# Repeating G for the experts with three bf16 products in place of one fp32 product

## The chip, the core and the metric

The program runs on one core of one Trainium2 chip. The time is device microseconds (us) of one execution; below, the median of several. Engines: PE is TensorE (matmul), PEld its weight loads, DVE is VectorE, ACT is ScalarE, POOL is GpSimd, SP is SyncE, which here only issues transfers.

## The reference, cut to what matters

```python
def _L0_cond_ref(x, A, B, adapter_ids):            # x: (8, 512, 2048), 64 adapters of rank 16
    Bx = jnp.einsum('bni,bri->bnr', x, B[adapter_ids])
    return jnp.einsum('bnr,bor->bno', Bx, A[adapter_ids]) * SCALING          # SCALING = 1

def _L0_ffn_ref(x, W_base, b_base, W_gate, A, B):  # 8 experts of rank 16, the best 2 kept
    result = jnp.einsum('bnd,od->bno', x, W_base) + b_base
    probs = jax.nn.softmax(jnp.einsum('bnd,ed->bne', x, W_gate), axis=-1)
    top_p, top_i = jax.lax.top_k(probs, 2)
    route_w = sum(one_hot(top_i) * top_p / sum(top_p))                        # shortened
    h = jnp.einsum('bnd,erd->bner', x, A)
    return result + jnp.einsum('bner,eor->bno', h * route_w[..., None], B)

x = x + _L0_ffn_ref(_L0_cond_ref(x, cond_A, cond_B, itok_B_4_50), W_base, b_base, W_gate, ffn_A, ffn_B)
```

## The kernel before, in words

The kernel never forms the large product of x and W. The first layer has rank 16 in each of the 8 batches, so everything behind it is folded into small matrices. With a, the 128 columns (8 batches by 16 ranks) of the gathered adapters A, it computes G = a W in four quarters of 512 outputs (q = 0 to 3), each the sum over 16 chunks of W's rows. For each batch and quarter it then needs a matrix M of 128 rows (8 experts by 16 ranks) and 512 columns: the batch's 16 rows of G repeated for each expert, plus the expert's own low-rank part. Per batch the work is: project x on the adapter (multiply_b), logits (multiply_head), routing on DVE, transpose of the routed values (turn_z), and 16 products with M (multiply_out), to whose result DVE adds bias and x (finish).

A *set* of M is one quarter q for four of the eight batches (g = 0 or 1): eight sets in the order of SETS (line 90), each made by multiply_m (lines 596 to 610). First it repeats G: four fp32 products of 32 rows (line 602), one for each strip of 32 partitions, into four PSUM banks, with fold_sb (zeros and ones, line 138) as weights and g_sb, G's copy in SBUF (line 134), as the moving operand. Then 16 products of 32 by 32 (line 607) add the low-rank part. ACT copies the four banks to m_sb (copy_m, line 399). An fp32 product stands in the trace as two records, so a set has 8 records of line 602 and 32 of line 607.

A chunk of W (1 MiB, multiply_w, line 593) is four fp32 products with 512 columns, 8 records. The ring for W has four slots: SP loads W(q, s), written here as quarter q and slot s, as soon as W(q-1, s) was used (load_w, line 243). A quarter of G adds up in one of two PSUM banks, g_ps[q % 2]; ACT copies it to g_sb (copy_g, line 388) and counts g_ready, which lets multiply_m(q, ...) run and frees the bank for quarter q + 2 (line 583). The banks g_ps also take outputs, and the set (3, 0) is made in both of them and in tok_ps and bx_ps (line 166).

The order of the work is written out by hand for each engine. PE's around the first sets is (lines 675 to 694): W(1,2), M(0,0), W(1,3), W(2,0), M(1,0), W(2,1), multiply_b(0), W(2,2), multiply_head(0), W(2,3), turn_z(0), W(3,0). Later: M(2,0) behind multiply_b(1), M(3,0) behind W(3,3) and four outputs of batch 2 (lines 715 to 722), and the four sets of g = 1 in pairs in the loops of batches 3 and 4 (lines 735 to 748). DVE's is: tables, the copies of the first logits (lines 479 to 491, for which line 672 on PE waits), then routing and finish in turn (lines 548 to 567). ACT's stands in lines 415 to 448, SP's in lines 241 to 326. POOL turns the bf16 table fold_raw into the fp32 table fold_sb (line 335), doubles the gathered B and issues most stores.

Of the kernel before, what the change touches and what calls it, by code (L numbers as in the profile page):

```python
# [6 lines left out]
BF16 = mybir.dt.bfloat16  # L7
# [5 lines left out]
P = 128  # L13
# [83 lines left out]
def adaln_ffn_kernel(nc, xT, ids, A, B, WT, bias, EgT, BeT, fold, spread, block8, rank_desc, ident, out):  # L97
    with ExitStack() as ctx:
        def sb(name, shape, dt=F32):
            return ctx.enter_context(nc.sbuf_tensor(name, shape, dt))  # L100
# [30 lines left out]
        b_sb = sb("b_sb", [P, B_SLOTS, CH, 2, RANK])  # L131
        be_sb = sb("be_sb", [P, DIM])
        warm_act = sb("warm_act", [P, 1])
        g_sb = sb("g_sb", [P, QUARTERS, QW])
        bias_sb = sb("bias_sb", [P, CH])
        ids_sb = sb("ids_sb", [1, BATCH], I32)
        fold_raw = sb("fold_raw", [P, ROUNDS, P], BF16)
        fold_sb = sb("fold_sb", [P, ROUNDS, P])
        mask_sb = sb("mask_sb", [P, 2, RANK])
        hd_sb = sb("hd_sb", [P, BATCH, 2, RANK])  # L140
        head_sb = sb("head_sb", [P, BATCH, HOLD])
# [56 lines left out]
        hd_ready = sem("hd_ready")  # L198
        head_done = sem("head_done")
        head_ready = sem("head_ready")  # L200
        g_ready = sem("g_ready")
        m_done = sem("m_done")
        m_ready = sem("m_ready")
# [124 lines left out]
        @block.gpsimd  # L328
        def _(pool):
            pool.wait_ge(ids_loaded, 16)  # L330
            for b, index in load_ids(pool, POOL_GATHERS):
                gather_a(pool, b, index, a_pooled)

            pool.wait_ge(consts_loaded, 16 * N_CONSTS)
            pool.tensor_copy(fold_sb[:, :, :], fold_raw[:, :, :]).then_inc(tables_ready, 1)

            for k in range(2):
                pool.tensor_copy(desc2[:, k, :], desc_raw[:, 0, :]).then_inc(desc_step, 1)
            pool.wait_ge(desc_step, 2)
            doubled = desc2.rearrange("p k e -> p (k e)")  # L340
            for s in range(STRIPS):
                pool.tensor_copy(desc_sb[:, s, :], doubled[:, EXPERTS - 2 * s:2 * EXPERTS - 2 * s]).then_inc(desc_step, 1)

            def double_b(b):
                slot = b % B_SLOTS
                pool.wait_ge(b_loaded[slot], 16 * (b // B_SLOTS + 1))
                if b >= B_SLOTS:
                    pool.wait_ge(bx_done, b - B_SLOTS + 1)
                pool.tensor_copy(b_sb[:, slot, :, :, :], b_raw[:, slot, :, :].unsqueeze(2).to_broadcast([P, CH, 2, RANK])).then_inc(b_ready, 1)  # L349

            for b in range(B_SLOTS + 1):
                double_b(b)
            stores = [0] * ALL_SLOTS
            for k, (b, q) in enumerate(STORE_ORDER[:-SP_STORES]):

                if k % QUARTERS == 0 and B_SLOTS < k // QUARTERS + 2 < BATCH:
                    double_b(k // QUARTERS + 2)
                slot = X_SLOT[b, q]
                pool.wait_ge(out_ready, OUT_NUMBER[b, (q + 1) * QC - 1] + 1)
                pool.dma_start(out[b, q], x_at[slot]).then_inc(x_stored[slot], 16)  # L360
                stores[slot] += 1
            for slot in range(ALL_SLOTS):
                pool.wait_ge(x_stored[slot], 16 * stores[slot])

        @block.scalar
        def _(act):
            act.wait_ge(ids_loaded, 16)
            for b, index in load_ids(act, ACT_GATHERS):
                gather_a(act, b, index, a_loaded)

            act.wait_ge(warm_ready, 1)
            act.activation(warm_act[:, :], z_sb[:, 0, 0, 0:1], ACT.Copy)

            act.wait_ge(a_first, 16)
            act.wait_ge(a_loaded, 16 * (BATCH - len(POOL_GATHERS) - 1))
            act.wait_ge(a_pooled, 16 * len(POOL_GATHERS))
            for s in (1, 3):
                pack_a(s * QC, (s + 1) * QC, lambda o, i: act.activation(o, i, ACT.Copy)).then_inc(a_act, 1)

            act.dma_start(spread_sb, spread).then_inc(consts_loaded, 16)  # L380
            act.dma_start(block8_sb, block8).then_inc(consts_loaded, 16)
            act.dma_start(ident_sb[:, :], ident).then_inc(ident_loaded, 16)
            act.dma_start(desc_raw, rank_desc).then_inc(consts_loaded, 16)
            act.dma_start(fold_raw[0:PARTS * QUAD, :, :], fold).then_inc(consts_loaded, 16)
            act.dma_start(fold_raw[PARTS * QUAD:P, :, :], fold[0:QUAD]).then_inc(consts_loaded, 16)
            act.dma_start(bias_sb[:, :], bias).then_inc(consts_loaded, 16)

            def copy_g(q):
                act.wait_ge(w_used, (q + 1) * QUARTERS)
                act.activation(g_sb[:, q, :], g_ps[q % 2][:, :], ACT.Copy).then_inc(g_ready, 1)  # L390

            def copy_m(q, g):
                n = SETS.index((q, g))
                act.wait_ge(m_done, n + 1)
                if g == 1 and q < len(RING):

                    act.wait_ge(x_stored[RING[q]], 16)
                for s in range(STRIPS):
                    act.activation(m_sb[:, g, q, s, :], m_bank[n][s][:, :], ACT.Copy).then_inc(m_ready, 1)  # L399

            def copy_bx(b):
                act.wait_ge(bx_done, b + 1)
                if b > 0:
                    act.wait_ge(hold_done, b)
                act.activation(bx_sb[:, :], bx_ps[:, :], ACT.Copy).then_inc(bx_ready, 1)  # L405

            def exp(b):
                act.wait_ge(shifted, b + 1)
                act.activation(exp_sb[:, :, :], shift_sb[:, :, :], ACT.Exp).then_inc(exp_ready, 1)

            def copy_zt(b):
                act.wait_ge(zt_done, b + 1)
                act.activation(zt_sb[:, b % Z_SLOTS, :], bx_ps[:, :], ACT.Copy).then_inc(zt_ready, 1)  # L413

            copy_g(0)
            copy_m(0, 0)
            copy_g(1)
            copy_m(1, 0)
            copy_bx(0)
            exp(0)  # L420
            copy_g(2)
            copy_zt(0)
            copy_bx(1)
            copy_m(2, 0)
            exp(1)
            copy_zt(1)
            copy_bx(2)
            exp(2)
            copy_zt(2)
            copy_g(3)  # L430
            copy_m(3, 0)
            copy_bx(3)
            exp(3)
            copy_zt(3)
            copy_bx(4)
            copy_m(0, 1)
            exp(4)
            copy_m(3, 1)
            copy_zt(4)
            copy_bx(5)  # L440
            copy_m(1, 1)
            exp(5)
            copy_m(2, 1)
            copy_zt(5)
            for b in range(6, BATCH):
                copy_bx(b)
                exp(b)
                copy_zt(b)

        @block.vector  # L450
        def _(dve):
# [23 lines left out]
            dve.wait_ge(desc_step, 3 + STRIPS)  # L475
            dve.tensor_scalar(ties[:, :, :, :], goes_first[:, :, :, :], -TIE, None, ALU.mult).then_inc(tables_ready, 1)

            dve.wait_ge(hl_done, 1)
            dve.tensor_copy(ht_sb, hl_ps[:, 0:P]).then_inc(ht_ready, 1)
            gates = [P, BATCH, EXPERTS]  # L480
# [2 lines left out]
                dve.scalar_tensor_tensor(out=heads_sb[:, :, at:at + EXPERTS], in0=hl_ps[:, P:EG].unsqueeze(1).to_broadcast(gates), scalar=0.5,  # L483
                                         in1=block8_sb[:, :, 0:1].to_broadcast(gates), op0=ALU.mult, op1=ALU.mult).then_inc(lg_ready, 1)
            dve.wait_ge(h_done, 1)
            dve.wait_ge(tables_ready, 2)
            dve.tensor_tensor(hd_sb[:, :, :, :],
                              h_ps.rearrange("p (b r) -> p b r", b=BATCH).unsqueeze(2).to_broadcast([P, BATCH, 2, RANK]),
                              mask_sb[:, :, :].unsqueeze(1).to_broadcast([P, BATCH, 2, RANK]), ALU.mult).then_inc(hd_ready, 1)
# [55 lines left out]
                    dve.scalar_tensor_tensor(out=x, in0=out_bank[OUT_BANK[n]][:, :], scalar=bias_sb[:, c:c + 1], in1=x,  # L545
                                             op0=ALU.add, op1=ALU.add).then_inc(out_ready, 1)

            dve.wait_ge(tables_ready, 3)
            routing(0)
            finish(0, 0, 8)  # L550
            routing(1)
            finish(0, 8, 12)
            finish(1, 0, 5)
            routing(2)
            finish(1, 5, 12)
            finish(2, 0, 8)
            finish(0, 12, 16)
            finish(1, 12, 16)
# [16 lines left out]
        def _(pe):  # L575
# [20 lines left out]
            def multiply_m(q, g):  # L596
                n = SETS.index((q, g))
                pe.wait_ge(g_ready, q + 1)
                part = slice(q * QW, (q + 1) * QW)
                for s in range(STRIPS):  # L600
                    rows = slice(s * QUAD, (s + 1) * QUAD)
                    pe.matmul(m_bank[n][s][:, :], fold_sb[rows, g, :], g_sb[rows, q, :], start=True, stop=False)  # L602
                for s in range(STRIPS):
                    for i in range(STRIPS):
                        rows = slice(i * QUAD, (i + 1) * QUAD)
                        j = (i + s) % STRIPS
                        mm = pe.matmul(m_bank[n][s][j * QUAD:(j + 1) * QUAD, :],  # L607
                                       hd_sb[rows, ROUNDS * s + g, :, :].rearrange("p e r -> p (e r)"), be_sb[rows, part],
                                       start=False, stop=True)
                mm.then_inc(m_done, 1)  # L610
# [68 lines left out]
            multiply_m(0, 0)  # L679
            multiply_w(1, 3)  # L680
            multiply_w(2, 0)
            set_copied(0, 0)
            multiply_m(1, 0)
            multiply_w(2, 1)
            multiply_b(0)
            multiply_w(2, 2)
            pe.wait_ge(head_ready, 1 + ROUNDS)
# [118 lines left out]
```

## Time and profile before

| | before |
|---|---|
| median of 3 runs | 246.86 us (246.39 to 247.22) |
| the profiled execution | 247.85 us |
| its span, first to last instruction | 246.2 us |
| PE busy | 237.9 us, 97% of the span |
| DVE, ACT, POOL busy | 123.0, 32.8 and 22.6 us |
| moved by the DMA engines | 88.57 MB, 360 GB/s over the span |

The profiled execution is 1.65 us longer than its span. The records of matmuls have modelled ends that overlap the next record, so the distance from one start to the next, not a record's length, tells what a matmul costs.

### The profile page before, as it was taken

The numbers are of one execution on the slowest core, as the hardware profiler recorded it, in microseconds if no ns is written. First come the engines' busy times: TensorE is split into PE (matmuls) and PEld (weight loads), VectorE is DVE, ScalarE is ACT, GpSimd is POOL, SyncE is SP. The second block draws the span as 40 slices with busy tenths as digits, with TensorE's granted clock in tenths as the row PEclk, the third lists the DMA queues.
The fourth block names the chain that finished last, engine by engine and source line by source line (L and its number), as shares of the span: only waits on it lengthen the run. The fifth ranks groups of instructions, "written<-read, shape, count | busy, mean of one in ns | idle before, by whom it ended". The sixth has DMA issues, their size and how long they took to land.

```text
span 246.2 us, 2878 instructions
## 1 busy us (share of the span) xinstructions
PE 237.9 (97%) x1107; PEld 102.0 (41%) x1107; DVE 123.0 (50%) x252; ACT 32.8 (13%) x64; POOL 22.6 (9%) x49
## 2 busy tenths in 40 slices
PE   7999999999999999999999999899989999999993
PEld 3433653333543444444343533343334344344441
DVE  0100040000536273395583980986198669659984
ACT  1300002230200400101300104300430010010000
POOL 2000020000001000100020030012001201101000
PEclk9999999999999999999999999999999999999999
DMA  5999999999999999989999999967887994833996
GB/s 204 359 402 418 416 422 418 419 422 415 421 420 423 423 419 386 426 334 307 381 346 421 425 421 428 383 284 285 328 329 298 331 391 174 362 149 165 383 390 259
DMA packets 15680, 88.57 MB, mean 360 GB/s; under 512 B 2162, under 2 KB 4594, under 8 KB 5682
## 3 DMA queue, kind: packets, MB, share of 16 engines
q1 hardware_dynamic: 10226, 58.14, 59.2%
q0 software_dynamic: 4128, 29.62, 29.5%
q10 hardware_dynamic: 1312, 0.62, 0.9%
q8 instruction: 9, 0.15, 0.2%
q14 instruction: 5, 0.04, 0.0%
HBM read 54.82 MB, written 33.55 MB: 359 GB/s over the span
## 4 chain that ended last, share of the span: by engine, by line
PE 84%; DMA 12%; SPq 1%; ACT 0%; DVE 0%; issue 0%; DVEq 0%
PE out_ps L652 32%; PE g_ps L593 17%; PE g_ps L652 14%; DMA m_sb<-WT 10%; PE bx_ps L621 10%; PE out_ps L607 3%; PE out_ps L602 3%; PE tok_ps L629 3%; PE tok_ps L667 2%; PE bx_ps L635 1%; DMA m_sb<-A 1%; SPq L221 1%; ACT m_sb L399 0%; DMA ids_sb<-ids 0%; PE g_ps L602 0%; PE g_ps L607 0%
## 5 line engine op out<-in xcount | busy, mean ns | idle before, releaser
L652 PE MATMUL out_ps<-zt_sb,m_sb 128*128 128x512 f32 x176 | 82.2, 599 | 1.6 <-ACT m_sb L399 1.6
L545 DVE SCALAR_TENSOR_TENSOR x_sb<-out_ps,bias_sb,x_sb 128x512 f32<-128x512 f32 x78 | 57.3, 748 | 28.6 <-PE out_ps L652 23.6
L593 PE MATMUL g_ps<-m_sb,a_sb 128*128 128x512 f32 x128 | 57.8, 598 | 0.9 <-DMA m_sb<-WT 0.9
L652 PEld LDWEIGHTS out_ps<-zt_sb,m_sb 128*128 128x128 f32 x176 | 32.2, 190 | 42.9 <-issue 36.7
L652 PE MATMUL g_ps<-zt_sb,m_sb 128*128 128x512 f32 x78 | 37.4, 594 | 0.0
L593 PEld LDWEIGHTS g_ps<-m_sb,a_sb 128*128 128x128 f32 x128 | 23.5, 190 | 30.2 <-issue 27.0
L545 DVE SCALAR_TENSOR_TENSOR x_sb<-g_ps,bias_sb,x_sb 128x512 f32<-128x512 f32 x33 | 24.4, 748 | 10.0 <-PE g_ps L652 7.7
L621 PE MATMUL bx_ps<-x_sb,b_sb 128*32 128x512 f32 x224 | 26.0, 595 | 0.0
L360 POOL DMA_DIRECT2D out<-x_sb x24 | 12.8, 532 | 105.5 <-DVE x_sb L545 105.5
L652 PEld LDWEIGHTS g_ps<-zt_sb,m_sb 128*128 128x128 f32 x78 | 14.6, 190 | 17.2 <-issue 15.5
L399 ACT ACTIVATE m_sb<-out_ps 128x512 f32<-128x512 f32 x28 | 14.5, 603 | 28.5 <-PE out_ps L607 28.5
L517 DVE TENSOR_REDUCE top<-tok_ps 128x4 f32<-128x32 f32 x8 | 1.5, 189 | 32.2 <-PE tok_ps L629 32.0
L405 ACT ACTIVATE bx_sb<-bx_ps 128x512 f32<-128x512 f32 x8 | 4.8, 597 | 76.1 <-PE bx_ps L621 76.1
L621 PEld LDWEIGHTS bx_ps<-x_sb,b_sb 128*32 128x32 f32 x224 | 6.6, 109 | 17.9 <-issue 17.9
L462 DVE TENSOR_SCALAR m_sb<-m_sb 128x128 f32<-128x128 f32 x1 | 0.2, 228 | 20.1 <-DMA bias_sb<-bias 20.1
L629 PEld LDWEIGHTS tok_ps<-head_sb,bx_sb 128*128 128x128 f32 x64 | 8.1, 191 | 4.9 <-issue 3.0
L413 ACT ACTIVATE zt_sb<-bx_ps 128x512 f32<-128x512 f32 x8 | 4.8, 597 | 40.4 <-PE bx_ps L635 40.4
L579 PE MATMUL out_ps<-z_sb 128*128 128x512 f32 x14 | 8.6, 780 | 1.6 <-DVE z_sb L453 1.6
L349 POOL COPY b_sb<-b_raw 128x512 f32<-128x512 f32 x8 | 4.9, 617 | 39.2 <-DMA b_raw<-B 39.2
L607 PE MATMUL out_ps<-be_sb,hd_sb 32*32 32x512 f32 x224 | 8.1, 599 | 0.0
L629 PE MATMUL tok_ps<-head_sb,bx_sb 128*128 128x24 f32 x64 | 8.1, 264 | 0.0
L602 PE MATMUL out_ps<-g_sb,fold_sb 32*128 32x512 f32 x56 | 8.0, 640 | 0.0
(75 smaller groups left out, 96.6 us busy)
## 6 DMA issues: line engine op xcount, KB each, us to landing
x_sb<-xT SPq DMA_DIRECT2D x28, 1024.0 KB, 12.4
out<-x_sb POOLq DMA_DIRECT2D x24, 1024.0 KB, 9.0
m_sb<-WT SPq DMA_DIRECT2D x16, 1024.0 KB, 13.3
out<-x_sb SPq DMA_DIRECT2D x7, 512.0 KB, 4.0
m_sb<-xT SPq DMA_DIRECT2D x3, 1024.0 KB, 14.7
out<-m_sb POOLq DMA_DIRECT2D x3, 1024.0 KB, 8.4
m_sb<-EgT SPq DMA_DIRECT2D x1, 1088.0 KB, 13.6
be_sb<-BeT SPq DMA_DIRECT2D x1, 1024.0 KB, 11.7
```

The costliest lines, as they stand in the source:

```text
L349: pool.tensor_copy(b_sb[:, slot, :, :, :], b_raw[:, slot, :, :].unsqueeze(2).to_broadcast([P, CH, 2, RANK])).then_inc(b_ready, 1)
L360: pool.dma_start(out[b, q], x_at[slot]).then_inc(x_stored[slot], 16)
L399: act.activation(m_sb[:, g, q, s, :], m_bank[n][s][:, :], ACT.Copy).then_inc(m_ready, 1)
L545: dve.scalar_tensor_tensor(out=x, in0=out_bank[OUT_BANK[n]][:, :], scalar=bias_sb[:, c:c + 1], in1=x, op0=ALU.add, op1=ALU.add).then_inc(o ...
L579: pe.matmul(out_ps[0][:, :], warm[:, 0:P], warm, start=True, stop=True)
L593: mm = pe.matmul(g_ps[q % 2][:, :], a_sb[:, c, :, :].rearrange("p b r -> p (b r)"), w_ring[:, s, i, :], start=(c == 0), stop=(c == CH - 1))
L602: pe.matmul(m_bank[n][s][:, :], fold_sb[rows, g, :], g_sb[rows, q, :], start=True, stop=False)
L607: mm = pe.matmul(m_bank[n][s][j * QUAD:(j + 1) * QUAD, :], hd_sb[rows, ROUNDS * s + g, :, :].rearrange("p e r -> p (e r)"), be_sb[rows, part],
L621: mm = pe.matmul(bx_ps[QUAD * j:QUAD * (j + 1), :], pair, x_chunk(b, c), start=(c < STRIPS), stop=(c >= CH - STRIPS))
L629: mm = pe.matmul(hold_ps[:, t, :], bx_sb[:, t * P:(t + 1) * P], head_sb[:, place(b), :], start=True, stop=True)
L652: pe.matmul(out_bank[OUT_BANK[n]][:, :], m_sb[:, b // STRIPS, c // QC, b % STRIPS, (c % QC) * P:(c % QC + 1) * P], zt_sb[:, b % Z_SLOTS, : ...
L667: mm = pe.matmul(hl_ps, a_sb[:, c, :, :].rearrange("p b r -> p (b r)"), eg_sb[:, c, :], start=(c == 0), stop=(c == CH - 1))
```

## The change

G is split into three bf16 parts whose sum is G: the high part is G rounded, the middle part what remains rounded, the third what then remains. ACT rounds the first two from PSUM (high_g, middle_g), DVE subtracts (split_g): first in place in PSUM, then into the third part. The products with the table of zeros and ones then take the three parts one behind the other, with the bf16 table itself as weights, so POOL's conversion and fold_sb are gone. The parts of quarter 3 lie in the last slot of W's ring, which is free by then. multiply_w(2, 1) moves ahead of multiply_m(1, 0).

```diff
-        g_sb = sb("g_sb", [P, QUARTERS, QW])
+        g_first = sb("g_first", [P, QUARTERS - 1, PARTS, QW], BF16)
+        g_last = w_ring[:, QUARTERS - 1, :, :].rearrange("p s n -> p (s n)").bitcast(BF16)[:, 0:PARTS * QW].rearrange("p (k n) -> p k n", k=PARTS)
+        g_parts = [g_first[:, q, :, :] for q in range(QUARTERS - 1)] + [g_last]
-        fold_sb = sb("fold_sb", [P, ROUNDS, P])
...
-            pool.tensor_copy(fold_sb[:, :, :], fold_raw[:, :, :]).then_inc(tables_ready, 1)
...
-            def copy_g(q):
+            def high_g(q):
                 act.wait_ge(w_used, (q + 1) * QUARTERS)
-                act.activation(g_sb[:, q, :], g_ps[q % 2][:, :], ACT.Copy).then_inc(g_ready, 1)
+                act.activation(g_parts[q][:, 0, :], g_ps[q % 2][:, :], ACT.Copy).then_inc(g_high, 1)
+
+            def middle_g(q):
+                act.wait_ge(g_rest, q + 1)
+                act.activation(g_parts[q][:, 1, :], g_ps[q % 2][:, :], ACT.Copy).then_inc(g_middle, 1)
...
-            copy_g(2)
+            high_g(2)
             copy_zt(0)
+            middle_g(2)
             copy_bx(1)
...
-            copy_g(3)
+            high_g(3)
+            middle_g(3)
             copy_m(3, 0)
...
+            def split_g(q):
+                whole = g_ps[q % 2][:, :]
+                dve.wait_ge(g_high, q + 1)
+                dve.tensor_tensor(whole, whole, g_parts[q][:, 0, :], ALU.subtract).then_inc(g_rest, 1)
+                dve.wait_ge(g_middle, q + 1)
+                dve.tensor_tensor(g_parts[q][:, 2, :], whole, g_parts[q][:, 1, :], ALU.subtract).then_inc(g_ready, 1)
+
+            split_g(0)
             dve.wait_ge(hl_done, 1)
...
+            split_g(1)
             routing(0)
+            split_g(2)
             finish(0, 0, 8)
...
             finish(1, 5, 12)
+            split_g(3)
             finish(2, 0, 8)
...
-                for s in range(STRIPS):
-                    rows = slice(s * QUAD, (s + 1) * QUAD)
-                    pe.matmul(m_bank[n][s][:, :], fold_sb[rows, g, :], g_sb[rows, q, :], start=True, stop=False)
+                for k in range(PARTS):
+                    for s in range(STRIPS):
+                        rows = slice(s * QUAD, (s + 1) * QUAD)
+                        pe.matmul(m_bank[n][s][:, :], fold_raw[rows, g, :], g_parts[q][rows, k, :], start=(k == 0), stop=False)
...
             multiply_w(2, 0)
+            multiply_w(2, 1)
             set_copied(0, 0)
             multiply_m(1, 0)
-            multiply_w(2, 1)
             multiply_b(0)
```

For quarters 0 and 1 high_g and middle_g stand one behind the other where copy_g stood. DVE's two waits on tables_ready count one less.

## Rows read from the trace of the kernel before

**Rows 1.** The page: busy time of the engines; PE's granted clock in 40 slices.

```profile
PE 237.9 (97%) x1107; PEld 102.0 (41%) x1107; DVE 123.0 (50%) x252; ACT 32.8 (13%) x64; POOL 22.6 (9%) x49
...
PEclk9999999999999999999999999999999999999999
```

**Rows 2.** Busy time by stretch: us, PE, PEld, DVE, ACT, POOL (records), clock, DMA share, GB/s.

```profile
48.65:66.88 18.23, 17.85 (x108) 7.25 (x108) 3.29 (x13) 3.80 (x8) 0.61 (x1) 1.00 1.02 420
...
92.00:145.00 53.00, 53.00 (x223) 22.47 (x222) 33.39 (x65) 5.82 (x12) 6.78 (x13) 1.00 0.97 382
145.00:182.00 37.00, 35.36 (x284) 13.24 (x283) 20.65 (x44) 9.68 (x20) 3.66 (x7) 1.00 0.87 350
```

**Rows 3.** The chain that ended last, in order of time: start us, us, what.

```profile
39.40 1.07 PE out_ps L602 x8
...
48.65 18.23 DMA m_sb<-WT
...
81.12 1.07 PE out_ps L602 x8
...
114.18 3.43 PE out_ps L652 x8
...
156.53 0.61 ACT m_sb L399
...
178.44 1.07 PE out_ps L602 x8
```

**Rows 4.** Timeline of the set (3, 0), PEld and PE: start us, us.

```profile
117.54 0.19 PEld L602 LDWEIGHTS g_ps<-g_sb,fold_sb 32*128 32x128 f32 x2 [0.76 <-DVE x_sb L545]
117.54 0.70 PE L602 MATMUL g_ps<-g_sb,fold_sb 32*128 32x512 f32 x2
...
117.65 0.19 PEld L602 LDWEIGHTS g_ps<-g_sb,fold_sb 32*128 32x128 f32 x2
...
118.07 0.59 PE L602 MATMUL g_ps<-g_sb,fold_sb 32*128 32x512 f32 x2
...
118.61 0.66 PE L607 MATMUL g_ps<-be_sb,hd_sb 32*32 32x512 f32 x8
```

**Rows 5.** Timeline from 35 to 55 us, SP's queue and PE.

```profile
35.45 0.33 SPq L246 DMA_DIRECT2D m_sb<-WT  x1
...
48.55 1.14 PE L602 MATMUL out_ps<-g_sb,fold_sb 32*128 32x512 f32 x8
...
50.71 3.70 PE L593 MATMUL g_ps<-m_sb,a_sb 128*128 128x512 f32 x8
...
54.34 3.64 PE L621 MATMUL bx_ps<-x_sb,b_sb 128*32 128x512 f32 x32
```

**Rows 6.** Transfers by line: the W issued at 35.45, and at 48.65 (last: us to landing).

```profile
m_sb<-WT SPq DMA_DIRECT2D x1, 1024.0 KB, 13.7
...
m_sb<-WT SPq DMA_DIRECT2D x1, 1024.0 KB, 18.2
```

**Rows 7.** Timeline around the end of turn_z(0) and the start of W(3,0).

```profile
65.77 0.73 PE L635 MATMUL bx_ps<-ident_sb,z_sb 128*128 128x128 f32 x4
...
67.01 3.67 PE L593 MATMUL g_ps<-m_sb,a_sb 128*128 128x512 f32 x8 [0.51 <-DMA m_sb<-WT]
```

**Rows 8.** Groups of instructions: shape xcount | busy us, mean ns | idle before.

```profile
L545 DVE SCALAR_TENSOR_TENSOR x_sb<-out_ps,bias_sb,x_sb 128x512 f32<-128x512 f32 x78 | 57.3, 748 | 28.6 <-PE out_ps L652 23.6
...
L390 ACT ACTIVATE g_sb<-g_ps 128x512 f32<-128x512 f32 x4 | 2.4, 597 | 21.2 <-PE g_ps L593 21.2
```

**Rows 9.** Timeline around 32 to 35 us: DVE's tables, PE's wait for the first logits.

```profile
32.36 0.29 DVE L476 TENSOR_SCALAR ties<-apart 128x256 f32<-128x256 f32 x1
...
34.83 0.14 PEld L672 LDWEIGHTS bx_ps<-ident_sb,m_sb 128*128 128x128 f32 x1 [0.24 <-issue]
```

**Rows 10.** Timeline behind W(3,3): the last copy of G, and DVE's next outputs.

```profile
114.22 0.60 ACT L390 ACTIVATE g_sb<-g_ps 128x512 f32<-128x512 f32 x1 [2.84 <-PE g_ps L593]
...
115.08 3.33 DVE L545 SCALAR_TENSOR_TENSOR x_sb<-out_ps,bias_sb,x_sb 128x512 f32<-128x512 f32 x4 [2.86 <-PE out_ps L652]
```

More of the change, by code:

```diff
@@ L200, in adaln_ffn_kernel @@
         head_ready = sem("head_ready")
+        g_high = sem("g_high")
+        g_rest = sem("g_rest")
+        g_middle = sem("g_middle")
         g_ready = sem("g_ready")
@@ L413, in copy_zt @@
                 act.activation(zt_sb[:, b % Z_SLOTS, :], bx_ps[:, :], ACT.Copy).then_inc(zt_ready, 1)
-            copy_g(0)
+            high_g(0)
+            middle_g(0)
             copy_m(0, 0)
-            copy_g(1)
+            high_g(1)
+            middle_g(1)
             copy_m(1, 0)
@@ L485, in _ @@
             dve.wait_ge(h_done, 1)
-            dve.wait_ge(tables_ready, 2)
+            dve.wait_ge(tables_ready, 1)
             dve.tensor_tensor(hd_sb[:, :, :, :],
@@ L546, in finish @@
                                              op0=ALU.add, op1=ALU.add).then_inc(out_ready, 1)
-            dve.wait_ge(tables_ready, 3)
+            dve.wait_ge(tables_ready, 2)
+            split_g(1)
             routing(0)
+            split_g(2)
             finish(0, 0, 8)
```

## The prediction

> **What bounds the kernel now.** I read the page first: PE is busy for 237.9 of 246.2 us at the full clock [rows 1]. Then the chain of waits in order of time: nearly all of it is PE, and the one long piece that is not is a transfer of W from 48.65 to 66.88 us [rows 3]. The table by stretch tells the two stages apart [rows 2]. Up to 66.88 the DMA engines are full (share 1.02, 420 GB/s) although PE is busy too (17.85 of 18.23 us). Between 92 and 145 PE has no gap (53.00 of 53.00), and the DMA share falls to 0.97 and then 0.87. So what PE saves before 67 us meets a transfer, and what it saves after 67 us goes to the end. At the seam, PE asks for W(3,0) and waits 0.51 us for it [rows 7].
>
> **One set of M.** Matmul records start 3.43 / 8 = 0.429 us apart (at 114.18 [rows 3]), which at 2.4 GHz is two cycles for each of 512 columns, and an fp32 product is two such records. The four strips of a set run side by side, since two records of each take 1.07 us together [rows 3]: 2 x 0.427 and 0.22 us of change between shapes. The change replaces two records per strip by three bf16 records. No row shows a bf16 product. I take one cycle for each column, 512 / 2.4 GHz = 0.213 us, an estimate: three parts need 3 x 0.213 + 0.22 = 0.86 us, **0.21 us less per set**. The bounds: a part can't be shorter than a weight load stands apart from the next, 0.11 us (117.54 and 117.65 [rows 4]), which gives 0.33 + 0.22 = 0.55, a gain of 0.52; and if a bf16 record took as long as an fp32 record, 3 x 0.427 + 0.22 = 1.50, a loss of 0.43. I choose 0.213 because an fp32 record of 512 columns takes just two cycles a column, which fits two narrow passes. The Trainium skill, "TensorE: Matmul & The Clock Gate", section "Wait — 56ns, not 53.3ns?", gives 215.7 ns from start to start for 512 columns in bf16; by it the gain per set would be 0.21 as well, and no run here shows it yet.
>
> Every part brings its own weight load, for the same 32 rows as the part before it. It is hidden if it fits under a pass. In the set (3, 0) the second loads start at 117.65 and end at 117.84, while the first matmuls of the same strips run until the next ones start at 118.07 [rows 4]. So a load of 0.19 us overlaps its own strip's matmul, and it would just fit under 0.213. The Trainium skill says otherwise in the same page, "Part 3: Packing small matmuls — row/col tiling", "The mechanism": a weight load overlaps running matmuls only when it goes to other rows. By that rule the loads of parts two and three come on top; rival 1 gives that time. For fp32 the trace contradicts it (0.19 us of load inside 0.53 us between starts).
>
> **The first two sets.** M(0,0) saves 0.21, and W(1,3), W(2,0) follow earlier. W(2,1) now comes directly behind W(2,0), so PE asks for it at 48.55 - 0.21 = 48.3, where before it asked at 50.71 [rows 5]. Its transfer is issued at 35.45, before anything the change touches on PE, and lands 13.7 us later, at 49.15 [rows 5, 6]. **New wait: about 0.9 us.** Behind it: W(2,1) runs from 49.25; W(2,1) took 54.34 - 50.71 = 3.63, so M(1,0) starts at 52.88; it took 50.71 - 48.55 = 2.16 and takes 1.95; multiply_b(0) starts at 54.83 in place of 54.34, **0.49 us late**. Head, W(2,2), W(2,3) and turn_z(0) shift with it. turn_z(0) ends for the next matmul at 65.77 + 0.73 - 0.17 (a record ends some 0.17 after the next may start) = 66.33, then at 66.82. W(3,0) is issued a little earlier, but lands where the bytes ahead of it in SP's queue put it, at 66.88 (48.65 + 18.2 [rows 6]), because that queue is never empty in this stretch. So W(3,0) starts at 67.0 before and after: **the first two sets and the moved chunk sum to 0**, and the margin is 0.2 us. W(2,1) is free 1.7 us earlier, so SP issues the load of W(3,1) and what stands behind it in SP's queue earlier; the engines are full, so they only queue longer.
>
> **The other six sets** lie in the stage that PE bounds: (2,0) at 81.12, (3,0) at 117.54 and four up to 178.44 [rows 3, 4]. **6 x 0.21 = 1.28 us.** In the two pairs of g = 1, ACT's first copy of the second set ends on the path (0.61 us at 156.53 [rows 3], and once more later); it starts when the set is done, so it moves along and is neither saved nor lengthened.
>
> **The split** costs two copies of 0.60 on ACT and two subtractions on DVE per quarter. Subtractions in PSUM are not in the trace; the nearest row is finish, 512 columns with one operand in PSUM, 0.75 us [rows 8]. Below that, 512 columns can hardly take less than the copy's 0.60; above, reading and writing the same bank could double it to 1.5. I take 0.75: G is ready 0.60 + 0.75 + 0.60 + 0.75 and four hand-overs of some 0.05 = 2.9 us after its last product, where it was 0.6.
> - Quarter 0: DVE is busy with its tables until 32.65 [rows 9]. The high part is long there; the rest of the split ends at 34.8 at the latest (0.45 earlier, since POOL drops its conversion ahead of those tables). The logits' copies queue behind it, and PE wants them at 34.83 [rows 9]. That costs PE 0 to 0.4 us, covered by the 0.9 us of waiting for W(2,1); without that cover it would be 0.4.
> - Quarter 1: ready some 2.9 us behind W(1,3), at 48; M(1,0) now starts at 52.88. Nothing. This is also what moving W(2,1) hides: in the old place, at 48.3, it would be close.
> - Quarter 2: ready at 69.4, copy_zt(0) between its copies included; the outputs that take its bank come four products behind W(3,0), at 74. Nothing.
> - Quarter 3: the tight one. ACT starts at 114.22 [rows 10], so the parts are there at 117.1, and PE wants them at 117.54 [rows 4]. Slack 0.4; nothing. DVE, which waits in between, does its outputs of batch 2 two us later than 115.08; it makes up for it during M(3,0), and the banks they free are wanted from 119.7 on, one each 0.86 us.
>
> **Sum.** 0 - 1.28 + 0 = -1.28 us on the profiled execution's 247.85 us: 246.57. That execution is 0.99 above the median of the runs; from the median, 246.86 - 1.28 = **245.6 us**.
>
> **The rivals.**
> 1. *The loads of the next part don't hide* (slower). Place: line 602 on PE, parts two and three on the same rows. Then a part is 0.18 + 0.213 = 0.39, a set 3 x 0.39 + 0.22 = 1.40, 0.33 more than now. Six sets: +1.98; the chain at the front ends 1.03 late in place of 0.49, so W(3,0) starts 0.37 later. +2.35: **249.2 us**. It turns slower where a part costs more than 0.427 x 2 / 3 = 0.285. Against it: rows 4. For it: the pass is only 0.03 longer than the load. Chance 0.14.
> 2. *The last split is late* (no change). If subtractions in PSUM take 1.5, quarter 3's chain is 4.4 us, the parts come at 118.6, and M(3,0) waits 1.1 us: -0.2, **246.7 us**. It decides from 0.95 per subtraction on. Nothing in the trace speaks for a doubling, nothing excludes it. Chance 0.16.
> 3. *The front counts as well*. If W(3,0) came earlier than it did here, the 0.42 us of the first two sets would count too: -1.7, **245.2 us**. Against it: share 1.02 and the wait at 67.01. Chance 0.10.
>
> **How the numbers follow.** The forecast has 0.60; measured, it falls between 245.0 and 246.4, given that three runs of before spread by 0.8 us. About 0.3% (0.74 us) is what a measurement of this kernel can tell from no change. Of the forecast's 0.60 some 0.07 fall within that; with rival 2 that is 0.23 for the same, forecast and rival 3 leave 0.63 for faster, rival 1 gives 0.14 for slower. The range takes forecast, rivals 2 and 3: 244.9 to 247.1, and leaves out rival 1.
>
> **What would show it.** Line 602's twelve records take 0.86 us per set in the chain, and their loads lie inside the matmuls. PE waits some 0.9 us for W at 48.3, W(3,0) starts at 67.0 again, and from there each set brings the end nearer by 0.21. M(3,0) starts without a wait on DVE. Wrong would be: a set of 1.0 us or more, a wait for DVE ahead of M(3,0), or a W(3,0) that starts later than 67.2.

## The result and the profile after

The changed kernel takes 244.01 us (median of 10 runs, 243.7 to 245.87) against 247.05 (10 runs, 246.13 to 248.73): ratio 0.9882, interval 0.9854 to 0.9909, some 2.9 us. The forecast was 1.28 us, and the time lies below the stated range. The sign was right, the size was not: the price of a set was wrong, and so was the reading that the front gives nothing. Executions more than 1.5% above the fastest of their kernel are left out of every comparison.

The profiled execution took 244.06 us, its span 242.4, 3.8 less than the span read before. The page of the changed kernel, busy time of the engines and PE's granted clock:

```profile
span 242.4 us, 2953 instructions
...
PE 235.0 (97%) x1139; PEld 101.5 (42%) x1139; DVE 127.9 (53%) x260; ACT 35.1 (14%) x68; POOL 22.2 (9%) x48
...
PEclk9999999999999999999999999999999999999999
```

Against [rows 1] PE has 2.9 us less to do, DVE 4.9 more and ACT 2.3 more, which holds PE up at one place only, the first logits (see e8). Now the chain that ended last of the changed kernel, in order of time (start us, us, what), which answers to [rows 3]; line 628 repeats G, line 633 adds the low-rank products, line 618 is W:

```profile
39.16 0.76 PE out_ps L628 x12
39.92 1.07 PE out_ps L633 x32
40.99 10.50 PE g_ps L618 x24
51.49 0.76 PE out_ps L628 x12
52.25 1.07 PE out_ps L633 x32
...
65.35 3.44 PE g_ps L618 x8
...
79.23 0.76 PE out_ps L628 x12
...
174.95 0.76 PE out_ps L628 x12
```

Two things to see. A repeat of G takes 0.76 us where it took 1.07, and the low-rank products behind it 1.07 where they took 1.09 (from 2.16 for both, [rows 5]): 0.33 us per set, not 0.21. And the long piece of W's transfer is gone from the chain: W(1,3), W(2,0) and W(2,1) run as one block of 24 records, with no wait for W(2,1), and W(3,0) starts at 65.19 in place of 67.01 [rows 7].

That splits the 3.8 us of the two spans at the start of W(3,0):

| | before | after | difference |
|---|---|---|---|
| to the start of W(3,0) | 67.0 | 65.2 | -1.8 |
| from there to the end of the span | 179.2 | 177.2 | -2.0 |

Behind W(3,0) stand six sets, and 6 x 0.33 = 2.0 accounts for all of it. What is to be explained is the front. The transfers show why PE doesn't wait there: in the view of DMA issues of the changed kernel, the W issued at 34.75 (W(2,1)) and the one issued at 48.09 (W(3,0)), last number the time to landing:

```profile
m_sb<-WT SPq DMA_DIRECT2D x1, 1024.0 KB, 11.9
...
m_sb<-WT SPq DMA_DIRECT2D x1, 1024.0 KB, 16.5
```

They land at 46.65 and 64.59, where in the execution read before they landed at 49.15 and 66.85 [rows 6]. The lead already shows between 6 and 14 us, where nothing of the change has run. Busy time by stretch of the kernel before and then of the changed one (last two columns: DMA share, GB/s):

```profile
6.00:10.00 4.00, 4.00 (x10) 1.82 (x9) 0.66 (x3) 1.53 (x4) 0.00 (x0) 1.00 1.04 348
10.00:14.00 4.00, 3.61 (x9) 1.33 (x7) 0.37 (x2) 0.49 (x1) 0.00 (x0) 1.00 0.96 382
```

```profile
6.00:10.00 4.00, 4.00 (x10) 1.85 (x9) 0.55 (x2) 1.43 (x4) 0.00 (x0) 1.00 1.08 398
10.00:14.00 4.00, 4.00 (x10) 1.72 (x10) 0.47 (x2) 0.59 (x2) 0.00 (x0) 1.00 1.01 411
```

348 and 382 GB/s against 398 and 411: 0.32 MB less in these 8 us, which at 420 GB/s is 0.75 us of the 2.3; where the rest arises I did not follow. The first question for experiments: is that late front a property of the kernel before, or of the one execution that I read?

### The profile page after: what moved, and what is told of

Read it like the earlier page. It is cut to its first block, busy times and chain, and to the rows that moved or that the text cites. A ratio compares the mean times of both kernels' runs of the same rounds, so it can differ in the third digit from the quotient of the medians.

```text
span 242.4 us, 2953 instructions
## 1 busy us (share of the span) xinstructions
PE 235.0 (97%) x1139; PEld 101.5 (42%) x1139; DVE 127.9 (53%) x260; ACT 35.1 (14%) x68; POOL 22.2 (9%) x48
## 4 chain that ended last, share of the span: by engine, by line
PE 97%; DVE 1%; ACT 0%; DVEq 0%; issue 0%
PE out_ps L678 32%; PE g_ps L618 23%; PE g_ps L678 14%; PE bx_ps L647 12%; PE out_ps L604 4%; PE out_ps L633 3%; PE tok_ps L655 3%; PE out_ps L628 2%; PE tok_ps L693 2%; PE bx_ps L661 1%; ACT m_sb L408 0%; PE g_ps L633 0%; DVE x_sb L567 0%; PE g_ps L628 0%; PE tok_ps L701 0%; DVE z_sb L466 0%
## 5 line engine op out<-in xcount | busy, mean ns | idle before, releaser
L618 PE MATMUL g_ps<-m_sb,a_sb 128*128 128x512 f32 x128 | 57.0, 595 | 0.0
L618 PEld LDWEIGHTS g_ps<-m_sb,a_sb 128*128 128x128 f32 x128 | 23.7, 190 | 28.0 <-issue 27.7
L567 DVE SCALAR_TENSOR_TENSOR m_sb<-out_ps,bias_sb,m_sb 128x512 f32<-128x512 f32 x8 | 5.6, 740 | 3.9 <-PE out_ps L678 3.9
```

The lines of the kernel that those rows point to most:

```text
L618: mm = pe.matmul(g_ps[q % 2][:, :], a_sb[:, c, :, :].rearrange("p b r -> p (b r)"), w_ring[:, s, i, :], start=(c == 0), stop=(c == CH - 1))
```

## The experiments

**The kernel before, again (e1).** No edit.

> The kernel before, run again, to see whether its slow front is its own or that execution's. In the profile read before the change the DMA engines moved 348 and 382 GB/s between 6 and 14 us, in the changed kernel's 398 and 411, and every transfer behind that lands 1.7 to 2.5 us later, W(3,0) at 66.85 against 64.59. Theory A (chance of the execution): the transfers of another execution of the same kernel land anywhere between those two, and where W(3,0) lands before 65.8, PE doesn't wait for it. Theory B (of the kernel before): W(3,0) lands at 66.5 to 67.2 again and PE waits 0.4 us or more. From the start of W(3,0) to the end of the span both expect 179.2 us.

Measured: ratio 1.0004 (0.9976 to 1.0031). W(3,0) lands at 64.80 (issued at 48.00, 16.8 us to landing), and PE starts it at 65.68 with no wait. View of DMA issues and timeline of PE in this execution of the kernel before:

```profile
m_sb<-WT SPq DMA_DIRECT2D x1, 1024.0 KB, 16.8
...
65.68 3.61 PE L593 MATMUL g_ps<-m_sb,a_sb 128*128 128x512 f32 x8
```

From there to the end of its span (244.8) it is 179.1 us, as expected. Theory A: the late landing belonged to the execution. The same kernel's W(3,0) landed at 66.85 once and at 64.80 once, and only in the first did PE wait for it.

**The changed kernel, again (e2).** No edit.

> The changed kernel, run again. Both theories expect 177.2 us from the start of W(3,0) to the end of the span, 0.76 us for the products that repeat G in a set and 1.07 for the low-rank products. Theory A: transfers land anywhere between 64.6 and 67 for W(3,0), and where they are late a wait for W(2,1) of up to 0.9 us shows. Theory B: W(3,0) lands at 64.4 to 64.8 again. Time against the kernel before: 0.985 to 0.992.

Measured: 244.43 us, ratio 0.9882 (0.9841 to 0.9924). W(2,1) landed at 47.53 and W(3,0) at 65.30, 0.9 and 0.7 later than in the first profile of the same kernel. W(3,0) started at 65.44, the end came 177.3 us later. So the landing spreads in the changed kernel too; theory B falls. At 65.30 it was just late enough to decide: in e2, and in e3 and e4 below, PE starts W(3,0) 0.11 to 0.14 behind the landing.

The traces alone leave one thing open. If the stage behind W(3,0) takes 179.2 and 177.2 us in every execution, as in nearly all traces, the spans give the start of W(3,0): 65.2 to 68.5 in 80 executions of the kernel before, 30 of them after 66.3; 64.8 to 67.0 in 16 of the changed kernel, one of them after 66.3. So both spread, but late starts are rarer in the changed kernel. Whether the change itself brings the transfers forward, and how, no run here shows.

**The move of W(2,1) alone (e3), and the change without it (e4).**

```diff
             multiply_w(2, 0)
+            multiply_w(2, 1)
             set_copied(0, 0)
             multiply_m(1, 0)
-            multiply_w(2, 1)
             multiply_b(0)
```

> The kernel before with only W(2,1) moved ahead of M(1,0); fp32 products as before. Theory 1 (the move only trades places; it is worth nothing by itself): ratio 0.997 to 1.003, and where W(2,1) lands after PE asks for it at about 48.5, a wait of up to 0.7 us that W(3,0) absorbs. Theory 2 (the move itself brings part of the unexplained 1.6 us, because the load of W(3,1) and what follows is issued 2 us earlier): ratio 0.994 or lower.

> The changed kernel with W(2,1) back behind M(1,0). M(1,0) then asks for the parts of quarter 1 at about 47.8, and in the changed kernel's trace they are ready at 47.41. Theory 1: no wait or one under 0.2 us, the same time as the changed kernel, 0.985 to 0.992 of before. Theory 2 (the move brings part of the gain): at least 0.5 us slower than the changed kernel, 0.990 to 0.995 of before.

Measured: the move alone 0.9998 (0.9969 to 1.0028); the change without it 0.9877 (0.9837 to 0.9917), 244.24 us against 244.43 of the changed kernel in the same comparison. The move carries none of the gain that these runs can resolve. Its profile has the wait that I forecast for the changed kernel, for this execution's W(2,1) landed at 48.51. Timeline of PE, move alone:

```profile
48.55 3.70 PE L593 MATMUL g_ps<-m_sb,a_sb 128*128 128x512 f32 x8 [0.56 <-DMA m_sb<-WT]
```

In e4 the parts of quarter 1 are there at 47.08, PE asks for them at 47.66 and does not wait, so the split alone would not have needed the move. What the move does is small: it puts W(2,1) next to W(2,0), with one change of shape less. From M(0,0) to multiply_b(0) the changed kernel takes 53.25 - 39.09 = 14.16 us, e4 53.12 - 38.77 = 14.35; that these 0.19 us are the change of shape is my reading.

**What a part costs (e5, e6, e7).**

```diff
-                for k in range(PARTS):
+                for k in range(1):                # e5
+                for k in range(2 * PARTS):        # e6, parts[k % PARTS]
```

e7 is the kernel before with its four fp32 products issued a second time, start=False.

> The changed kernel with the first of the three parts alone in the products that repeat G (parts two and three are left out). It measures what one part costs. Theory P (a part is one pass of 0.213 us, its loads are hidden, and only the first load after a change of shape is seen): with 0.76 us for three parts, one part takes 0.33 us from the first product of line 628 to the first of line 633. Theory Q (part of a load is seen at each part, and the change of shape costs as much as it does in fp32, 0.22): 0.40 us. By P the span is about 6 x 0.43 = 2.6 us shorter than the changed kernel's behind W(3,0).

> The changed kernel with every part multiplied twice (the sum holds 2 G in place of G). Theory P: 0.76 + 3 x 0.213 = 1.40 us for line 628 in each set. Theory Q: 1.30 us (0.22 + 6 x 0.18). By P the stage behind W(3,0) is 6 x 0.64 = 3.8 us longer than in the changed kernel, 181.0 us.

> The kernel before with the fp32 products that repeat G issued twice (the sum holds 2 G). Theory P: the four records per strip run 0.427 us apart, and the seen overhead of the set stays that of one first load, 1.07 + 0.853 = 1.92 us. If the overhead of 0.22 belonged to each fp32 product instead of to the change of shape, it would be 2.14.

One execution of each was measured, for its trace. The set (2, 0) in the chain of e5, of e6 and of e7:

```profile
78.74 0.33 PE out_ps L628 x4
```

```profile
81.08 1.41 PE out_ps L628 x24
```

```profile
81.43 1.07 PE out_ps L602 x8
82.50 0.86 PE out_ps L605 x8
```

One part 0.33, three 0.76, six 1.41: a line with (1.41 - 0.33) / 5 = 0.216 us per part and 0.11 left over. In fp32 a second product adds 0.86, which leaves 1.07 - 0.86 = 0.21. That is theory P: the loads of later parts cost nothing, and something is paid once per change of shape, 0.11 us in bf16 and 0.21 in fp32. The difference of 0.10 is what my price missed. Each of the two is near the length of one weight load of its type, 0.183 us in fp32 and 0.093 in bf16 by their rows, and the first load of a set has nothing to hide behind. That it is this load is argued from the rows, not shown: no run changed the load alone, or the change of shape alone. The times agree to 0.4 us: behind W(3,0) e5 is 2.5 us shorter than the changed kernel (174.7, 2.6 expected), e6 4.2 longer (181.4; 3.8 expected from 1.40), with 0.25 of the excess behind its last set. e7 came out worse than its products: 187.2 us behind W(3,0), where 179.2 + 6 x 0.86 = 184.4 was due (see the last section).

e5 shows the seam too. Its first two sets are shorter still, so PE comes earlier to W(3,0), which lands at 64.54, no sooner than in the changed kernel (64.59). Timeline of PE, e5:

```profile
64.63 3.67 PE L618 MATMUL g_ps<-m_sb,a_sb 128*128 128x512 f32 x8 [0.35 <-DMA m_sb<-WT]
```

Now the transfer decides. The changed kernel stood 0.6 us away from that: landed 64.59, started 65.19.

**1 MiB more at the front (e9, e10), a miss.** x(3,2) is loaded once more, into its own place, ahead of the first logits' table.

```diff
+            sp.dma_start(x_at[11], xT[3, 2]).then_inc(extra, 16)
             sp.dma_start(eg_sb, EgT).then_inc(eg_loaded, 16)
...
+            sp.wait_ge(extra, 16)
             load_x(3, 2)
```

> The kernel before with 1 MiB more to load at the front: x(3,2) is loaded once more, ahead of the first logits' table, into its own place. At 420 GB/s every transfer behind it lands 2.5 us later: W(3,0) at 67.3 to 69.4 in place of 64.8 to 66.9. Theory A (the front counts only where PE, and not the transfer of W(3,0), is late): PE waits for W(3,0), starts it 0.1 to 0.2 after its landing, and the time is 1 to 2.5 us over that of the kernel before. Rival (the front has more slack than the landing of W(3,0) says): no more than 0.5 us longer.

> The changed kernel with the same 1 MiB more at the front. Theory A: PE waits 1 to 2 us for W(2,1) and again for W(3,0), which starts at the same time as in the kernel before with the same load, within the spread of the landings; the first two sets give nothing, and the two kernels differ by the six later sets alone, 6 x 0.33 = 2.0 us. Rival (all eight sets count wherever W lands): they differ by 2.6 us or more, and W(3,0) starts 0.5 us earlier.

Measured: 1.0122 (1.0087 to 1.0157) and 1.0017 (0.999 to 1.0044). But the load came too early in the queue: in both it made PE wait 2.9 us for W(1,0), until 27.5 and 27.7, and everything on PE moved behind that, so that PE no longer waited for W(2,1) or W(3,0). Neither theory was tested as meant; the load had to go behind W(2,0). The two runs show the opposite case instead: behind that wait no transfer holds PE up, in either kernel. From W(1,1) to W(3,0), at a granted clock of 1.00, the kernel before takes 70.81 - 36.30 = 34.51 us here and 65.68 - 31.17 = 34.51 in e1, the changed kernel 70.07 - 36.46 = 33.61 here. So the first two sets and the move give 0.90 us where PE is the bound; 0.66 + 0.19 = 0.85 was due. The times are 1.05% or 2.6 us apart, with 2.0 + 0.9 due.

**The same load ahead of W(2,1) (e11, e12).**

```diff
             load_x(0, 2)
+            sp.dma_start(x_at[11], xT[3, 2]).then_inc(extra, 16)
             load_w(2, 1)
```

> The kernel before with the extra 1 MiB (x(3,2), loaded once more into its own place) ahead of the load of W(2,1) in place of ahead of the first logits' table, so that only W(2,1) and what follows it in SP's queue lands 2.5 us later. Theory A (the first two sets count only as far as the landing of W(3,0) lets them): W(2,1) lands at 49.3 to 51.5, W(3,0) at 67.2 to 69.3; PE asks for W(3,0) at 65.7 and starts it 0.1 to 0.2 after its landing; the time is 1.3 to 3 us over the kernel before. Rival (the front has more slack): under 0.7 us longer.

> The changed kernel with the same 1 MiB ahead of the load of W(2,1). Theory A: PE asks for W(2,1) at 47.8 to 48.0 and waits for it 1.2 us or more; W(3,0) starts 0.1 to 0.2 after its landing, which spreads from execution to execution as in the kernel before with the same load; from there to the end 177.2 us against 179.2, so the two differ by about 2.0 us, not by the 2.6 of eight sets. Rival: W(3,0) starts 0.5 us or more earlier relative to its landing than in the other kernel, and they differ by 2.6 us or more.

Measured: 1.0098 (1.0065 to 1.0131) and 1.0010 (0.9982 to 1.0038): 2.4 us over the kernel before and some 3 us over the changed kernel, so 0.9% or 2.2 us apart (1.6 by the medians, 248.89 and 247.28). With intervals of 0.3% each, these times can't tell 2.0 from 2.6; the traces do. W(3,0) landed at 67.29 and at 67.11. Timeline of PE, the kernel before with the load:

```profile
50.45 3.70 PE L596 MATMUL g_ps<-m_sb,a_sb 128*128 128x512 f32 x8
...
67.40 3.67 PE L596 MATMUL g_ps<-m_sb,a_sb 128*128 128x512 f32 x8 [1.17 <-DMA m_sb<-WT]
```

and the changed kernel with the load:

```profile
49.31 3.70 PE L621 MATMUL g_ps<-m_sb,a_sb 128*128 128x512 f32 x8 [1.74 <-DMA m_sb<-WT]
...
67.26 3.67 PE L621 MATMUL g_ps<-m_sb,a_sb 128*128 128x512 f32 x8 [0.38 <-DMA m_sb<-WT]
```

This is the course of the prediction, to the step: where W is late, the changed kernel waits for W(2,1), then for W(3,0), both kernels start W(3,0) when it has landed, and what is left are the six sets, 246.7 - 67.40 = 179.3 against 244.5 - 67.26 = 177.2. The chain of reasoning held; the state of the transfers that it was applied to was a late one. By the spans, 15 of 80 executions of the kernel before start W(3,0) at 67.0 or later.

**The split of quarter 0 earlier (e8).** One thing in the changed kernel's trace runs against it. Timeline of DVE, PEld and PE at the first logits:

```profile
33.76 0.69 DVE L497 TENSOR_TENSOR g_first<-g_ps,g_first 128x512 bf16<-128x512 f32 x1 [0.66 <-ACT g_first L399]
34.37 0.28 DVE L501 COPY m_sb<-tok_ps 128x128 f32<-128x128 f32 x1
...
34.70 0.14 PEld L698 LDWEIGHTS bx_ps<-ident_sb,m_sb 128*128 128x128 f32 x1 [0.81 <-DVE m_sb L501]
...
35.56 3.60 PE L618 MATMUL g_ps<-m_sb,a_sb 128*128 128x512 f32 x8
```

DVE's copies of the logits stand behind the split, and PE's transpose waits for them: from W(1,1) to W(1,2) it is 35.56 - 31.12 = 4.44 us, in e1 35.15 - 31.17 = 3.98. The prediction's quarter 0 had 0 to 0.4 us for it. It depends on when PE gets there: in e2, the same kernel, PE starts W(1,1) 0.7 us later and the delay is gone (35.78 - 31.81 = 3.97). e8 moves split_g(0) on DVE ahead of its wait for the constants.

```diff
+            split_g(0)
             dve.wait_ge(consts_loaded, 16 * N_CONSTS)
...
-            split_g(0)
             dve.wait_ge(hl_done, 1)
```

> The changed kernel with the split of quarter 0 moved on DVE ahead of its wait for the constants, where DVE is idle from 10.5 to 30.2 us; the parts of quarter 0 are then ready at about 27 us and the copies of the first logits no longer queue behind the split. Theory L (the split delays the first logits): the transpose of the logits starts with W(1,1)'s end and W(1,2) follows W(1,1) by 3.97 us from start to start as in the kernel before, in place of 4.44 us; 0.1 to 0.5 us faster than the changed kernel, all of it only where W(3,0) lands early enough. Rival: the delay is absorbed by the transfer of W(3,0), and the time is that of the changed kernel, 0.988 of before.

Measured: 244.01 us, 0.9879 (0.9836 to 0.9922). Timeline of DVE, PEld and PE in e8:

```profile
24.95 0.70 DVE L477 TENSOR_TENSOR g_ps<-g_ps,g_first 128x512 f32<-128x512 f32 x1 [14.37 <-ACT g_first L395]
...
34.27 0.14 PEld L698 LDWEIGHTS bx_ps<-ident_sb,m_sb 128*128 128x128 f32 x1 [0.24 <-issue]
...
35.24 3.60 PE L618 MATMUL g_ps<-m_sb,a_sb 128*128 128x512 f32 x8
```

W(1,2) follows W(1,1) by 35.24 - 31.26 = 3.98 us again, and the transpose's load no longer waits for DVE (0.81 us for L501 before), so the delay and its cause are shown. From W(1,1) to W(3,0) it is 64.87 - 31.26 = 33.61, as in e10; the changed kernel takes 65.19 - 31.12 = 34.07. The six spans are 242.0 to 242.7 (the changed kernel's ten of the first result: 242.0 to 244.2). What it gains lies within what these comparisons tell apart: the delay is gone, a gain in time is not shown.

## Why the prediction was wrong, step by step

- *One set of M, 0.21 us less*: failed, mis-sized. A repeat of G was priced at 0.86 us and took 0.76. The pass was right, 0.216 measured for 0.213. I carried the 0.22 us of change between shapes over from fp32 unchanged; in bf16 it is 0.11, and the low-rank products save another 0.02. Measured 0.33. On six sets that is 0.7 us of the miss. The Trainium skill's 215.7 ns ("TensorE: Matmul & The Clock Gate", "Wait — 56ns, not 53.3ns?") agrees with the 0.216 measured here.
- *The first two sets and the moved chunk sum to 0*: failed. That W(3,0) "lands where the bytes ahead of it in SP's queue put it, at 66.88" was true of one execution. In six others of kernels without an extra load and without a part left out or doubled (after, e1 to e4, e8) it landed at 64.56 to 66.31, and in four of them before 65.2. Where it is early, PE is the bound and the first two sets count, as rival 3 had it at 0.10 and as e9 and e10 show; where it is late they don't, as e11 and e12 show. The margin decided, and I gave it from a single trace: the landing's spread of 2.3 us is more than the gain that was at stake. With e1 in place of the first profile the front gives 65.68 - 65.19 = 0.49 us: 0.66 from two sets and 0.19 from the move, less 0.46 for the logits, and 0.10 not accounted for. Why the landing spreads stays open. The trace had a sign of a late front that I passed over when I called the transfer up to 66.88 the one long piece of its chain that isn't PE. There is a second, W(0,1), for which PE waited 0.39 us at 14.00; in e1 and in the changed kernel's first profile PE runs W(0,0) to W(1,0) without a wait. From the chain of the kernel before:

```profile
7.01 6.95 DMA m_sb<-WT
```

- *The wait of 0.9 us for W(2,1)*: did not occur in the changed kernel's two profiles (landings 46.65 and 47.53, asked for at some 48.0 and 48.2). It occurred in e3 (0.56) and e12 (1.74).
- *Rival 1, loads that don't hide*: falls. Timeline of the set (3, 0) in the changed kernel, which answers to [rows 4]:

```profile
115.31 0.09 PEld L628 LDWEIGHTS g_ps<-m_sb,fold_raw 32*128 32x128 bf16 x2 [0.76 <-issue]
115.32 0.39 PE L628 MATMUL g_ps<-m_sb,fold_raw 32*128 32x512 bf16 x2
...
115.33 0.10 PEld L628 LDWEIGHTS g_ps<-m_sb,fold_raw 32*128 32x128 bf16 x2
...
115.55 0.38 PE L628 MATMUL g_ps<-m_sb,fold_raw 32*128 32x512 bf16 x2
```

The second part's load comes directly behind the first's and lies inside the first part's product on the same rows. The rule of the Trainium skill ("TensorE: Matmul & The Clock Gate", "Part 3: Packing small matmuls — row/col tiling", "The mechanism") that loads overlap only products on other rows does not hold here; the slope of e5 and e6 says the same.
- *Rival 2, the last split is late*: falls. Timeline of ACT and DVE behind W(3,3), which answers to [rows 10]:

```profile
111.99 0.60 ACT L395 ACTIVATE m_sb<-g_ps 128x512 bf16<-128x512 f32 x1 [2.84 <-PE g_ps L618]
...
112.62 0.70 DVE L495 TENSOR_TENSOR g_ps<-g_ps,m_sb 128x512 f32<-128x512 f32 x1 [2.63 <-ACT m_sb L395]
...
113.35 0.60 ACT L399 ACTIVATE m_sb<-g_ps 128x512 bf16<-128x512 f32 x1 [0.77 <-DVE g_ps L495]
...
113.98 0.69 DVE L497 TENSOR_TENSOR m_sb<-g_ps,m_sb 128x512 bf16<-128x512 f32 x1 [0.66 <-ACT m_sb L399]
```

Reading and writing the same bank costs 0.70, no more than reading it. The parts are ready at 114.67, 2.7 us after W(3,3), and M(3,0) starts at 115.32: 0.65 us to spare for the 0.4 forecast. The hand-overs, put at 0.05 each without a row, took 0.03.
- *Right*: six sets behind W(3,0) count fully, the copies on ACT move along, quarters 1 and 2 wait for nothing, quarter 0 costs PE 0 (e2) to 0.46 (the changed kernel's first profile). None of the three signs of being wrong that the prediction named came about: all three looked for a slower outcome, and both misses lie on the faster side.

Together: 8 x 0.33 + 0.19 - 0 to 0.46 = 2.4 to 2.8 us where transfers are early, 2.0 where W(3,0) is late in both, against 2.9 measured with an interval of 2.2 to 3.6. The shortest spans on record, 244.4 and 242.0, differ by 2.4. That late starts are rarer in the changed kernel is in the 2.9 too, and these runs don't resolve it further.

## What to carry to other kernels

Where a transfer and an engine run neck and neck, one trace says who waited in that execution, not who decides: take the spread of the landing from several executions of the same kernel before writing a saving off against it. Price a short burst of products as passes plus what is seen once per change of shape, and price that second term anew when the type changes. Work put ahead on an in-order engine is free only if what stands behind it is not wanted yet; a stretch in which that engine is idle, here DVE's before its constants, is the place for it.

## What the runs showed that I had not expected

The store of an output's quarter holds up the first set of g = 1 more nearly than any view of the kernel before told. ACT may not copy that set into the ring's first slot before x(2,2) is stored from there. In the kernel before the store is issued at 141.60 and lands after 8.4 us, 1.6 before ACT starts at 151.57. In other executions it took 7.3 to 13.7 us. In e9 and e11 ACT's copy starts 0.1 us or less behind its end, and in e7 it ended on the path, for 13.68 us of the chain:

```profile
143.62 13.68 DMA out<-m_sb
...
157.32 0.02 ACTq L397
157.38 0.60 ACT m_sb L399
```

In e1 ACT starts this copy 84.5 us behind W(3,0); with three products of 0.86 more that makes 154.5 in e7, and 157.4 is 2.9 later, which is the 2.8 us that e7 lost beyond its forecast. In the changed kernel the store is issued at 139.04, takes 8.2 us and leaves 1.5.

A wait can cost more than itself. In e10 PE waited 2.85 us for W(1,0), and the granted clock fell to its lower level, 1.2 of 2.4 GHz, for the products that followed (stretches of e10, clock third from the right):

```profile
24.00:27.70 3.70, 0.89 (x3) 0.06 (x1) 0.00 (x0) 0.60 (x1) 0.00 (x0) 0.95 1.02 416
27.70:29.00 1.30, 1.26 (x2) 0.75 (x3) 0.00 (x0) 0.00 (x0) 0.00 (x0) 0.50 1.03 413
29.00:31.00 2.00, 2.00 (x3) 0.77 (x3) 0.21 (x2) 0.00 (x0) 0.18 (x1) 0.56 1.00 414
```

W(1,0)'s 8 records took 5.18 us there, 5.27 in e9 behind a wait of 2.87, and 3.6 to 3.7 where W(1,0) came in time. In the traced execution of e12 PE waited 1.74 us for W(2,1) and the clock stayed at 1.00; three of its twelve executions have a mean clock of 0.99, as e10's has, and no trace shows where theirs fell.
